# Token rows stored transposed, summed on TensorE and centred by VectorE, with four 256-wide column blocks

**Trace summary.** The page is one execution under the profiler, slowest core; times in us unless marked ns, Lnnn a source line. Parts: engine busy times, 40 slices in busy tenths (PEclk is TensorE's granted clock), DMA queues, the critical chain, the costliest instruction groups (busy, mean ns, idle before and its releaser), DMA issues.

```text
span 2085.8 us, 27882 instructions; the slowest of 8 cores (2076.0 to 2085.8 us)
## 1 busy us (share of the span) xinstructions
PE 1978.5 (95%) x10624; PEld 1005.4 (48%) x10624; DVE 762.3 (37%) x1613; ACT 536.0 (26%) x1257; POOL 120.2 (6%) x147
## 2 busy tenths in 40 slices
PE   1689999999999999989999999999999999999896
PEld 1568844444444444445474445444456444444342
DVE  4577341504044315487458663000005132101055
ACT  2566311111111111124221223321111111111144
POOL 1044110000010000000000000000000000000000
PEclk9899999999999999999999999999999999999998
DMA  9997886728188856789859995554413989749785
GB/s 201 258 271 187 155 147 114 140 39 158 29 149 154 152 132 202 169 193 252 221 115 231 250 253 130 106 101 101 101 35 121 236 233 238 167 88 204 174 290 209
DMA packets 81523, 349.64 MB, mean 168 GB/s; under 512 B 8944, under 2 KB 41712, under 8 KB 61040
## 3 DMA queue, kind: packets, MB, share of 16 engines
q0 software_dynamic: 19296, 150.68, 42.6%
q1 hardware_dynamic: 25488, 165.72, 24.0%
q10 hardware_dynamic: 36608, 31.47, 4.7%
HBM read 416.71 MB, written 81.79 MB: 239 GB/s over the span
## 4 chain that ended last, share of the span: by engine, by line
PE 85%; DMA 7%; DVE 5%; issue 1%; ACT 0%; DVEq 0%; POOL 0%; ACTq 0%; POOLq 0%; SPq 0%
PE ps L719 78%; PE ps L697 3%; PE ps L731 3%; DMA ring<-wtn 2%; PE ps L684 2%; DVE bst L921 1%; DMA misc<-xp 1%; DMA ring<-bw 1%; DMA reg<-mk 1%; DMA ring<-wtw 1%; DMA xT<-xp 1%; DVE ring L913 1%; DVE xT L985 1%; DVE bst L989 1%; DVE misc L981 0%
## 5 line engine op out<-in xcount | busy, mean ns | idle before, releaser
L719 PE MATMUL ps<-ring,xT 128*128 128x512 bf16 (+1 forms) x7808 | 1611.8, 367 | 15.2 <-DMA ring<-bw 9.1
L719 PEld LDWEIGHTS ps<-ring,xT 128*128 128x128 bf16 x7808 | 766.0, 98 | 829.0 <-issue 23.2
L828 ACT ACTIVATE evs<-ps 128x512 bf16<-128x512 f32 (+1 forms) x256 | 146.0, 570 | 1257.5 <-PE ps L719 629.4
L719 PE MATMUL ps<-misc,xT 128*128 128x512 bf16 x768 | 167.7, 379 | 0.0
L891 DVE TENSOR_REDUCE msum<-reg 128x2 f32<-128x2048 bf16 x56 | 127.5, 2284 | 109.0 <-DMA reg<-mk 108.8
L913 DVE TENSOR_SCALAR ring<-ring,bm 128x512 bf16<-128x512 bf16 (+1 forms) x280 | 76.3, 350 | 213.9 <-DMA ring<-wtw 213.8
L830 ACT ACTIVATE ps<-ps 128x512 f32<-128x512 f32 (+1 forms) x272 | 153.7, 565 | 0.0
L798 ACT ACTIVATE xT<-ps 128x1024 bf16<-128x1024 bf16 x128 | 120.4, 1037 | 19.9 <-PE ps L684 18.7
L1023 DVE COPY sst<-ps 128x28 f32<-128x28 f32 x16 | 2.9, 184 | 327.5 <-PE ps L697 327.5
L719 PEld LDWEIGHTS ps<-misc,xT 128*128 128x128 bf16 x768 | 75.1, 98 | 90.4
L1093 DVE TENSOR_SCALAR misc<-xT,sst 128x2048 f32<-128x2048 bf16 x16 | 20.5, 1284 | 266.8 <-DMA y<-misc 266.5
(11 more groups left out here) (90 smaller groups left out, 735.7 us busy)
## 6 DMA issues: line engine op xcount, KB each, us to landing
ring<-bw POOLq DMA_DIRECT2D x29, 2048.0 KB, 15.6
ring<-wtw POOLq DMA_DIRECT2D x16, 2048.0 KB, 19.6
misc<-x SPq DMA_DIRECT2D x64, 512.0 KB, 10.7
reg<-mk POOLq DMA_DIRECT2D x56, 512.0 KB, 7.1
y<-misc SPq DMA_DIRECT2D x24, 1024.0 KB, 12.4
stga<-evs ACTq DMA_DIRECT2D x128, 128.0 KB, 6.7
xT<-stga SPq DMA_DIRECT2D x16, 1024.0 KB, 9.4
x1s<-xT SPq DMA_DIRECT2D x16, 1024.0 KB, 15.5
```

The lines of the kernel that those rows point to most:

```text
L719: ins = pe.matmul(b[:, 0:nw], lhsT(t, k), w[:, (k - k0) * nw:(k - k0 + 1) * nw], start=(k == 0), stop=(k == KC - 1 and not low))
L828: sc.activation(out, p, AF.Copy, accum_out=acol[:, col:col + 1])
```

**Timings so far.**

| What | us |
|---|---|
| Two timed runs | 2093.9 and 2318.47 (median 2206.19) |
| The profiled execution, its own time | 2087.68 |
| Its span, slowest of 8 cores | 2085.8 |
| TensorE matmul busy | 1978.5 (95%) |
| VectorE busy | 762.3 (37%) |
| ScalarE busy | 536.0 (26%) |
| TensorE's share of the chain that ended last | 85% |
| DMA's share of that chain | 7% |

**Computes.**

```python
def layer(x):
    w_masked = weight * repeat(block_mask, 32, 32)      # 4096 x 4096, 32 x 32 blocks
    x = x + layernorm(layernorm(x) @ w_masked.T)        # part a
    n = layernorm(x)
    gate = softmax_of_top2(n @ gate_W.T)                # 28 experts
    h = (n @ lora_A.T) * gate * 2.0                     # rank 8 each
    return x + layernorm(n @ base_W.T + h @ lora_B.T)   # part b
```

**Modification.** The host lays the rows out transposed, so a loaded tile has features on the partitions. ScalarE rounds it to bf16 into xT; TensorE multiplies the rounded tile by a matrix of ones, which puts each token's sum on all partitions; VectorE subtracts the sum divided by 4,096 from the fp32 tile and writes bf16 into xT. The transposes, their copies out of PSUM, GpSimd's share of the rounding and the unused matmuls go. There are four 256-wide blocks in place of two. SyncE loads tile 0, then, after the first block of weights has landed, tiles 1 to 3; GpSimd starts each further block of masks and weights once tile 3, 7 or 15 has landed, and SyncE goes on with tiles 4 and 8 once blocks 1 and 2 have landed. TensorE follows a fixed list, FIRST. The variance is taken later, during the first two 512-wide blocks: ScalarE squares half a tile, VectorE sums it over the 16 feature blocks, and TensorE adds over the partitions.

```diff
+NARROW = 4
...
-    for j in range(2):
+    for j in range(NARROW):
         a.append(Job(j * NW, NW, j, [(n, 0, 32)], ALL))
         n += 1
-    for w, tiles in ((1, ALL), (2, ALL), (3, ALL), (4, G0), (5, G0), (6, G0),
+    for w, tiles in ((2, ALL), (3, ALL), (4, G0), (5, G0), (6, G0),
                      (7, ALL), (6, G1), (5, G1), (4, G1)):
-        a.append(Job(w * SW, SW, w + 1, [(n, 0, 16), (n + 1, 16, 32)], tiles))
+        a.append(Job(w * SW, SW, w + 2, [(n, 0, 16), (n + 1, 16, 32)], tiles))
...
-WARM_TO = 5
-WARM = 16
-
-
-SHARED = 7
-
-
-AHEAD = 8
-
-
-BACKLOG = {7: [0, 1, 2, 3], 9: [4, 5, 6, 7], 11: [8, 9], 13: [10, 11],
-           15: [12, 13, 14, 15]}
+FIRST = """s0 0.0 s1 s2 1.0 s3 2.0 3.0 0.1 1.1 2.1 s4 3.1 s5 4.0 s6 4.1 s7 5.0
+5.1 6.0 6.1 7.0 7.1 0.2 1.2 2.2 s8 3.2 4.2 s9 5.2 s10 6.2 7.2 s11 8.0 8.1 s12
+9.0 9.1 s13 10.0 10.1 s14 11.0 11.1 s15 12.0 8.2 13.0 9.2 14.0 10.2 15.0 12.1
+13.1 14.1 15.1 11.2 12.2 13.2 14.2 15.2""".split()
...
-    done = 1
-    yield "tp", None, [0]
-    for t in range(NT):
-        while done < NT and done <= t + (1 if t < 4 else 2):
-            yield "tp", None, [done]
-            done += 1
-        yield "a", JA[0], [t]
-        for e in BACKLOG.get(t, []):
-            yield "a", JA[1], [e]
-    for job in JA[2:8]:
-        for sub in job.subs:
+    for word in FIRST:
+        if word[0] == "s":
+            yield "sm", None, [int(word[1:])]
+        else:
+            t, c = word.split(".")
+            yield "a", JA[int(c)], [int(t)]
+    for sub in JA[3].subs:
+        yield "a", JA[3], sub
+    for job in JA[4:9]:
+        for i, sub in enumerate(job.subs):
             yield "a", job, sub
-    for sub in JA[8].subs[:2]:
-        yield "a", JA[8], sub
+            if job in JA[4:6] and i % 2:
+                yield "vs", None, [4 * (2 * JA.index(job) - 8 + i // 2)]
+    for sub in JA[9].subs[:2]:
+        yield "a", JA[9], sub
     n = 0
-    for job in JA[8:]:
+    for job in JA[9:]:
...
+    XSET = [0, 1, 2, 3, 0, 1, 2, 3, 0, 1, 2, 4, 0, 2, 4, 0]
...
+            def columns(c):
+
+                item = JA[c].pieces[0][0]
+                where, _, uses = PLACE[item]
+                w = wslot(item)
+                if c == 2:
+                    g.wait_ge(c_r0, max(t for t in range(NT) if XSET[t] == 3) + 1)
+                if c == 3:
+                    g.wait_ge(c_r0, max(t for t in range(NT) if XSET[t] == 0) + 1)
+                g.dma_start(w[:, 0:SLOT // 2], wtn[c][:, 0:SLOT // 2]
+                            ).then_inc(s_na[c], 16)
+                g.dma_start(w[:, SLOT // 2:SLOT], wtn[c][:, SLOT // 2:SLOT]
+                            ).then_inc(s_w[where], 16)
...
-            def normalised(t):
-
-                g.wait_ge(c_r0, t + 1)
-                g.wait_ge(c_tp, 4 * (xprev(t) + 1))
-                g.tensor_scalar(xn(t)[:, 2048:4096], xf(t)[:, 2048:4096],
-                                S("nm0", t), None, ALU.add).then_inc(c_xq, 1)
-
-            mask_of(0, 4)
-            g.dma_start(ring[:, 0:SLOT // 2], wtn[0][:, 0:SLOT // 2]).then_inc(s_wa, 16)
-            g.dma_start(ring[:, SLOT // 2:SLOT], wtn[0][:, SLOT // 2:SLOT]
-                        ).then_inc(s_w[0], 16)
-            for t in range(NT):
-                if t == 3:
-                    mask_of(4, 4)
-                    a_piece(JA[1], 0)
-                if t >= SHARED:
-                    normalised(t)
-                if t == 4:
-                    mask_of(8, 2)
-                if t in (8, 10, 12):
-                    mask_of(t + 2, 2)
-                if t == LAST_IN_MISC:
-                    g.wait_ge(c_xn, LAST_IN_MISC + 1)
-                    g.wait_ge(c_xq, LAST_IN_MISC + 1 - SHARED)
-                    a_piece(JA[2], 0)
-            g.wait_ge(c_xn, LAST_IN_RING + 1)
-            g.wait_ge(c_xq, LAST_IN_RING + 1 - SHARED)
-            a_piece(JA[2], 1)
+            for c in range(NARROW):
+                if c:
+                    last = (3, 7, 15)[c - 1]
+                    g.wait_ge(s_x[XSET[last]], 16 * (xuse(last) + 1))
+                mask_of(4 * c, 4)
+                columns(c)
             mask_of(16, 8)
-            a_piece(JA[3], 0)
-            made = 24
-            for j in range(3, len(JA)):
+            a_piece(JA[4], 0)
+            a_piece(JA[4], 1)
+            mask_of(24, 8)
+            a_piece(JA[5], 0)
+            made = 32
...
+            def token_rows(t):
+                if xprev(t) is not None:
+                    sy.wait_ge(c_r0, xprev(t) + 1)
+                elif XSET[t] == 4:
+                    sy.wait_ge(c_mr, 12)
+                if t in (1, 4, 8):
+                    first = {1: 0, 4: 1, 8: 2}[t]
+                    sy.wait_ge(s_w[first], 16)
+                sy.dma_start(xf(t), xp_ap[t * 128:(t + 1) * 128, :]
+                            ).then_inc(s_x[XSET[t]], 16)
+
             for t in range(NT):
-                if xprev(t) is not None:
-                    sy.wait_ge(c_xn, xprev(t) + 1)
-                    if xprev(t) >= SHARED:
-                        sy.wait_ge(c_xq, xprev(t) + 1 - SHARED)
-                if t == 1:
-                    sy.wait_ge(s_me[2], 16)
-                if t == 2:
-                    sy.wait_ge(s_w[0], 16)
-                sy.dma_start(xf(t), xp_ap[t * 128:(t + 1) * 128, :]
-                             ).then_inc(s_x[XSET[t]], 16)
+                token_rows(t)
...
-            def warm(n):
-
-                wait_bank(pe, n)
-                for k in range(WARM):
-                    pe.matmul(bank(n)[:], lhsT(0, k), slot(0)[:, 0:512],
-                              start=True, stop=True)
...
+                elif kind == "sm":
+
                     t = tiles[0]
-                    if kind == "tp":
-                        if t == 0:
-                            pe.wait_ge(s_id, 16)
-                        pe.wait_ge(c_xn, t + 1)
-                        rows = xn(t)
-                    else:
-                        pe.wait_ge(c_h, t + 1)
-                        rows = slot(t)
+                    if t == 0:
+                        pe.wait_ge(c_on, 2)
+                    pe.wait_ge(c_xc, t + 1)
+                    wait_bank(pe, u)
+                    for k in range(KC):
+                        ins = pe.matmul(bank(u)[:, 0:128], ones[:], lhsT(t, k),
+                                        start=(k == 0), stop=(k == KC - 1))
+                    ins.then_inc(c_sm, 1)
+                    u += 1
+                elif kind == "vs":
+
+                    pe.wait_ge(c_sa, tiles[0] + 4)
+                    wait_bank(pe, u)
+                    for i in range(4):
+                        ins = pe.matmul(bank(u)[:, i:i + 1],
+                                        sqp[:, i * 128:(i + 1) * 128], S("one"),
+                                        start=True, stop=True)
+                    ins.then_inc(c_vs, 1)
+                    u += 1
+                elif kind == "th":
...
-                    if job is JA[0] and tiles[0] <= WARM_TO:
-                        warm(u)
...
-            def normalised(t):
-                sc.wait_ge(c_r0, t + 1)
-                if xprev(t) is not None:
-                    sc.wait_ge(c_tp, 4 * (xprev(t) + 1))
-                n = 2048 if t >= SHARED else D
-                sc.activation(xn(t)[:, 0:n], xf(t)[:, 0:n], AF.Identity,
-                              bias=S("nm0", t)).then_inc(c_xn, 1)
+            def rounded(t):
+
+                sc.wait_ge(s_x[XSET[t]], 16 * (xuse(t) + 1))
+                if t == 8:
+                    sc.wait_ge(c_mr, 8)
+                if t == 12:
+                    sc.wait_ge(c_r0, max(e for e in range(NT) if XSET[e] == 1) + 1)
+                if t == 14:
+                    sc.wait_ge(c_r0, max(e for e in range(NT) if XSET[e] == 2) + 1)
+                sc.activation(slot(t), xf(t), AF.Copy).then_inc(c_xc, 1)
+
+            def squares(n):
+
+                t, h = n // 2, n % 2
+                sc.wait_ge(c_r0, NT)
+                if n == 0:
+                    sc.wait_ge(c_mr, 16)
+                else:
+                    sc.wait_ge(c_sr, n)
+                sc.activation(sqb, slot(t)[:, 2048 * h:2048 * (h + 1)], AF.Square
+                              ).then_inc(c_sq, 1)
...
+                elif kind == "sm":
+                    if tiles[0] + 1 < NT:
+                        rounded(tiles[0] + 1)
+                    u += 1
...
+                        if job in JA[4:6] and (t // 4) % 2 == 0:
+                            e = 16 * (JA.index(job) - 4) + 8 * (t // 8) + 2 * (t % 4)
+                            squares(e)
+                            squares(e + 1)
...
-            def token_stats(t):
-                v.wait_ge(s_x[XSET[t]], 16 * (xuse(t) + 1))
-                for c in range(8):
-                    vf(v.bn_stats(bst[:, 6 * c:6 * c + 6],
-                                  xf(t)[:, 512 * c:512 * (c + 1)]))
-                vw()
-                vf(v.bn_aggr(S("mv0", 2 * t, 2), bst[:]))
```

(250 more changed lines are left out.)

41 lines of the change are left out of this document (22 added, 19 removed).

**Predicted.** TensorE was taken to bound the kernel, with the load of rows, masks and weights bounding the part changed. From about 2092 us, minus 22, no change in idle time, plus 7, gave 2077 us, range 2050 to 2098.

**Outcome.** Slower: a run takes 6.6% more time than it did.

| What | us |
|---|---|
| Before, median of all 10 runs beside these | 2091.35 |
| Changed kernel, median of all 11 runs | 2229.89 |
| Ratio, with its 95% interval | 1.066 (1.0648 to 1.0672) |
| Span of the profiled execution, before and after | 2085.8 and 2226.9 |

The change makes the kernel about 138 us slower.

What follows compares the result with a forecast made beforehand.

Steps and rivals of the forecast that it cites:

- The squares and sums take 35 us for four tiles: Variance on ScalarE and VectorE: through one buffer, some 35 us for four tiles, against about 54 us of TensorE for eight.
- 5 us are enough for stalls: Variance pass: squares and sums fit narrowly beside TensorE's work, with 5 us allowed for stalls.
- strongest contrary case: Waits of some 15 us at four variance sums, low clock at start: 2140 us; slower by over 2% had chance 0.07.
- Rows and weights in turn: Start: three blocks and eight tiles load in 133 us; with some 20 us more, third block usable near 153 us.
- TensorE idles 74 us, as before: Start: TensorE has 79 us of work until the third block is usable, so idles some 74 us; no change.
- hand-offs as a guess of 20 us: Start: some 20 us guessed for the start and the hand-offs, on top of 133 us of loads.
- Leaving out the unused matmuls saves 21.7 us: TensorE: the removed unused matmuls free 21.7 us, entered in the sum as minus 22.
- the sums cost as much as the transposes: TensorE: transposes are traded for as many 128-wide sums, 2.5 us per tile of 32, so nothing is won.
- the two more narrow blocks cost 2 us: TensorE: two more blocks in 256-wide pieces cost about 2 us.

**Why the prediction was wrong.**

The forecast was 2077 us, between 2050 and 2098; the changed kernel took 2228 us. The main cause of the loss is the variance pass. Without it the kernel was 26 us slower than the kernel before in place of 138, so the pass cost 112 us. VectorE's program puts four groups of sums, 44 us each, among the masks and weights of the next blocks, and TensorE has only two blocks of 512 columns, 221 us in the kernel before, to cover them. From 377 to 711 us TensorE lost 113 us, and whichever engine was freed, another one met the delay.

- **The squares and sums take 35 us for four tiles while TensorE needs 54 us for eight, so 5 us are enough for stalls.** This step failed: the two blocks took 113 us more, not 5. It had the size of a group wrong: 44 us, since a sum took 3.62 us and not the 2.28 of a mask piece, and since squares and sums took turns on one buffer. And it set the group alone against TensorE's time, though on VectorE the same queue also carries the next eight mask pieces, the wait for weights and their masking, some 48 us from the end of the first group to the start of the second (452.7 to 500.2). With two buffers for the squares a group took 31 us and the kernel 2171 us. With squares and sums all on VectorE and TensorE not waiting for them, the kernel took 2211 us with all four groups of sums and 2130 us with two.
- **In the strongest contrary case TensorE waits 15 us at each of the four sums, and the low clock costs the rest of the gain: 2140 us.** The mechanism was seen, the size wasn't: the four waits were 20.5, 24.6, 37.3 and 10.5 us, 92.9 in all. (Four waits of 15 us with the whole gain gone would have been 2152 us by the forecast's own terms.) They are also not the whole of it. With the sums kept and TensorE's wait taken away the kernel took 2189 us, since ScalarE waited up to 45.6 us for VectorE with the copies out of PSUM behind its squares. With the squares on VectorE as well, and still no wait, it took 2211 us, since weights came 58 us late. The Trainium skill ("PSUM — Partial Sum Buffer", section "Engine vs sequencer instructions") says that the queues of ScalarE and VectorE are strictly first in, first out, and that matmuls start in program order. The trace agrees: TensorE stood 92.9 us before products whose result is first needed, by the normalisation of the first tiles, at 918 us.
- **Rows and weights in turn let the third block of 256 columns be used at 153 us, and TensorE idles 74 us, as before.** The rates were near (161 and 314 GB/s against 154 and 327). But the third block was used at 169.6 us, and TensorE idled 106.8 us in the first 400. The sum took hand-offs as a guess of 20 us and left ScalarE out. Its queue held roundings behind copies that waited for stores to land, 23.9 us in all, as four buffers now took 64 KB stores one by one; tile 9 made TensorE wait 17.6 us. With eight store buffers, and without the variance, the kernel took 2095 us in place of 2112. The sum also had the third block's weights start when the DMA was free; they were issued at 152.4 us, 27 us after the masks ahead of them, since their place held tile 7's rows until VectorE had centred it.
- **Leaving out the unused matmuls saves 21.7 us, the sums cost as much as the transposes, and the two more narrow blocks cost 2 us.** This was right: the unused matmuls are gone, 512 sums took 39.3 us and 512 transposes 39.4 (24.5 and 14.9), and at full clock 1,024 matmuls of 256 columns take 112.1 us where 512 of 512 columns take 110.8. But the start lost 17 us all the same: 31 us more of idle time, less the 21.7, and some 7 us more in the remaining matmuls. Part of these 7 are matmuls right after a wait: the first 32 took 5.31 us in place of 3.66, at a granted clock of 0.67 (40 to 60 us).

What is left over: without the variance and with eight store buffers the kernel is 0.5% slower than before, 9 us. Its first 1,024 columns were done at 357.5 us, 3 us earlier than in the kernel before, and later TensorE waited 8.1 us for masked weights, a wait that the kernel before doesn't have. So the new start, so mended, neither won nor lost much; what it would be with the variance placed elsewhere wasn't measured.

**What to carry to other kernels.**

Work that is moved "off the path" to an engine with free time has to fit that engine's gaps in program order, next to everything that already stands there. With the variance VectorE was busy for only 183 of 320 us, which looks free; its gaps without the variance, 40 and 60 us, were what counted. Add up the elapsed time of the whole stretch of its program, with its waits for DMA and for other engines, against the time that TensorE can cover. A wait in the profile names the engine that was stopped first; take that wait away in a run before you call it the cause.

**What wasn't expected of the hardware.**

A VectorE sum over 16 blocks with the elements 512 bytes apart took 3.62 us for 2,048 elements; the sum of contiguous elements took 2.28. With bf16, 256 bytes apart, it took 3.6 too. The two kinds also differ in their results, 128 and 2 for each partition, and no run here parts the two. The Trainium skill ("SBUF — State Buffer", section "Door 1: The DMA port swizzle") says that each access that crosses to a new 16-byte line pays a penalty. These numbers agree with it, but they don't show it, for the reason just given.

After a wait of 24.6 us the next 64 matmuls of 512 columns took 15.35 us at a granted clock of 0.91, and the 64 after them 13.98 at 1.00.
